# A linear-attention block on one core: q with tokens on partitions, the denominator summed on VectorE

**Trace summary.** One profiled execution on the slowest core, in us unless ns is written; L12 is line 12 of the kernel. 1 busy time (PEld: TensorE's weight loads), 2 busy tenths in 40 slices (PEclk: granted clock), 3 DMA queues, 4 the chain that ended last, 5 costly groups with the idle time before them and its releaser, 6 DMA issues.

```text
span 207.4 us, 3521 instructions
## 1 busy us (share of the span) xinstructions
PE 193.6 (93%) x1364; PEld 180.1 (87%) x1364; DVE 140.3 (68%) x291; ACT 114.4 (55%) x208; POOL 25.2 (12%) x28
## 2 busy tenths in 40 slices
PE   7789999999999999999998999978999999999960
PEld 7679999999998888899888898858898999999950
DVE  0678939796746683755595579389574935935993
ACT  3358679776345853822792397879496634522110
POOL 3000220407003000000030030002030200200311
PEclk9999999999999999999999999996999999999998
DMA  4945889680000000000000000000000001102022
GB/s 163 393 147 173 313 312 384 248 277 31 0 3 0 0 0 3 0 0 0 3 0 0 2 3 0 0 2 3 0 0 0 3 0 51 54 0 101 2 104 101
DMA packets 5344, 14.91 MB, mean 72 GB/s; under 512 B 720, under 2 KB 1104, under 8 KB 5328
## 3 DMA queue, kind: packets, MB, share of 16 engines
q1 hardware_dynamic: 4896, 14.29, 19.3%
q10 hardware_dynamic: 432, 0.39, 0.6%
HBM read 12.59 MB, written 2.10 MB: 71 GB/s over the span
## 4 chain that ended last, share of the span: by engine, by line
PE 71%; DVE 10%; ACT 7%; issue 5%; DMA 3%; POOLq 1%; POOL 1%; ACTq 0%; DVEq 0%
PE ps L256 15%; PE ps L258 15%; PE ps L257 15%; PE ps L309 3%; PE ps L435 3%; PE ps L388 3%; PE ps L392 3%; PE ps L390 3%; DMA ws_sb<-ws 3%; PE ps L352 2%; PE ps L412 2%; PE ps L280 2%; DVE wtok L1127 2%; PE ps L276 1%; PE ps L287 1%
## 5 line engine op out<-in xcount | busy, mean ns | idle before, releaser
L620 ACT ACTIVATE xhi_ring<-x_ring 128x512 fp32r<-128x512 f32 (+1 forms) x36 | 27.1, 769 | 4.0 <-DMA x_ring<-x 3.3
L256 PE MATMUL ps<-wtok_hi,xhi_ring 128*128 128x256 f32 x96 | 27.6, 287 | 0.0
L257 PE MATMUL ps<-wtok_hi,xlo_ring 128*128 128x256 f32 x96 | 27.2, 283 | 0.0
L258 PE MATMUL ps<-wtok_lo,xhi_ring 128*128 128x256 f32 x96 | 27.1, 283 | 0.0
L1165 DVE TENSOR_TENSOR xlo_ring<-x_ring,xhi_ring 128x512 fp32r<-128x512 f32 x16 | 11.0, 689 | 15.6 <-ACT xhi_ring L620 15.6
L753 ACT ACTIVATE x_ring<-ps,vecs 128x512 f32<-128x512 f32 x16 | 11.0, 686 | 18.8 <-PE ps L258 18.8
L620 ACT ACTIVATE xn_hi<-ps 128x512 fp32r<-128x512 f32 x24 | 13.1, 592 | 14.6 <-PE ps L309 14.5
L257 PEld LDWEIGHTS ps<-wtok_hi,xlo_ring 128*128 128x128 f32 x96 | 18.4, 192 | 0.0
L258 PEld LDWEIGHTS ps<-wtok_lo,xhi_ring 128*128 128x128 f32 x96 | 18.4, 192 | 0.0
L256 PEld LDWEIGHTS ps<-wtok_hi,xhi_ring 128*128 128x128 f32 x96 | 18.4, 192 | 0.0
L256 PE MATMUL ps<-c_hi,xhi_ring 128*128 128x256 f32 x64 | 18.0, 281 | 0.0
(11 more groups left out here) (139 smaller groups left out, 536.9 us busy)
## 6 DMA issues: line engine op xcount, KB each, us to landing
x_ring<-x SPq DMA_DIRECT2D x15, 512.0 KB, 5.2
out<-h SPq DMA_DIRECT2D x8, 256.0 KB, 2.1
wtok<-conv_w SPq DMA_DIRECT2D x2, 512.0 KB, 4.2
wtok<-qkv_w SPq DMA_DIRECT2D x1, 768.0 KB, 7.1
x_ring<-x SPq DMA_DIRECT2D x2, 256.0 KB, 4.2
k<-freq SPq DMA_DIRECT2D x1, 512.0 KB, 8.1
x_ring<-chan SPq DMA_DIRECT2D x1, 512.0 KB, 3.8
v<-w SPq DMA_DIRECT2D x1, 384.0 KB, 5.7
```

The source lines that it names most:

```text
L256: nc.tensor.matmul(bank_ap, w_hi, m_hi_, start=first, stop=False)
L257: nc.tensor.matmul(bank_ap, w_lo, m_hi_, start=False, stop=False)
L258: return nc.tensor.matmul(bank_ap, w_hi, m_lo_, start=False, stop=last)
L620: nc.scalar.activation(dst, src, ACT.Copy).then_inc(done, 1)
```

**Timings so far.**

| what | value |
|---|---|
| time, median of 3 runs | 210.52 us (209.66 to 210.82) |
| the profiled execution: its own time, span | 209.15 us, 207.4 us |
| granted TensorE clock, mean | 0.988 |
| busy: PE, weight loads, DVE, ACT, POOL | 93%, 87%, 68%, 55%, 12% |
| PE busy from 62 to 105 us (attention, first half) | 43.00 of 43 us |
| PE busy from 105 to 123 us, from 123 to 142 us | 16.97 of 18 us, 16.68 of 19 us |
| PE busy from 142 to 190 us (conv) | 47.84 of 48 us |
| PE busy from 190 us to the end | 10.25 of 17 us |

**Computes.**

```python
h = einsum('bhid,oi,od->bho', x, weighted_sum, weight)           # B=4, N=512 tokens, C=256
x = layernorm(h)
qkv = einsum('bnc,fc->bnf', rmsnorm(x, scale1), qkv_w)           # 16 heads of 16 channels
q, k = phi(q), phi(k)                                            # phi(t) = exp(-0.5 * t * t)
kv = einsum('bhnd,bhne->bhde', k, v)
z = 1.0 / (einsum('bhnd,bhd->bhn', q, k.sum(2)) + 1e-06)
out = einsum('bhnd,bhde,bhn->bhne', q, kv, z)
x = x + gamma * (einsum('bnc,oc->bno', out, proj_w) + proj_b)    # "x1" in the kernel
hdd = gelu(einsum('bnc,hc->bnh', rmsnorm(x, scale2), conv1_w) + conv1_b)
h = h + x + gamma * (einsum('bnh,ch->bnc', hdd, conv2_w) + conv2_b)
h = h + real(ifft(fft(layernorm(h)) @ w_sparse)) + bias          # "ffn" in the kernel
```

**Change tried.** q is made with tokens on partitions, by matmuls of 256 columns that have xn as the weight operand, in place of matmuls of 512 columns that have the weights there. The denominator's matmuls are gone: TensorE turns the column of k sums into rows that repeat over all partitions (`spread_ksum`), VectorE multiplies them into q and sums over the 16 channels of each head, and scales q by the reciprocal there. The expansion of z and its transpose are gone; TensorE transposes the scaled q instead (`q_turn`), and its two parts are split out of PSUM. v is copied out of PSUM by ScalarE instead of VectorE. `h_bias` and `h_plus_x1` of all batches stand in the conv stage, and some orders change.

```diff
-        q = wtok[:, :, :].rearrange("p a n -> p (a n)").rearrange("p (r c n) -> p r c n", r=2, c=CH)
+        q = wtok[:, :, :].rearrange("p a n -> p (a n)").rearrange("p (r t n) -> p r t n", r=2, t=TT)
...
-                for c in range(CH):
-                    if j < TT:
-                        rows = slice(j * P, (j + 1) * P)
+                if j < TT:
+                    rows = slice(j * P, (j + 1) * P)
+                    for c in range(CH):
                         nc.tensor.matmul(ps[:, bank, :], xn_hi[:, b, c, rows], qkv_hi[:, c, C:3 * C],
                                          start=(c == 0), stop=False)
                         nc.tensor.matmul(ps[:, bank, :], xn_hi[:, b, c, rows], qkv_lo[:, c, C:3 * C],
                                          start=False, stop=False)
                         mm = nc.tensor.matmul(ps[:, bank, :], xn_lo[:, b, c, rows], qkv_hi[:, c, C:3 * C],
                                               start=False, stop=(c == CH - 1))
-                    else:
-                        o = slice((j - TT) * P, (j - TT + 1) * P)
-                        mm = split_mm(ps[:, bank, :], qkv_hi[:, c, o], qkv_lo[:, c, o], xn_hi[:, b, c, :],
-                                      xn_lo[:, b, c, :], c == 0, c == CH - 1)
+                if j >= TT:
+                    for t in range(PAIR):
+                        rows = slice((PAIR * (j - TT) + t) * P, (PAIR * (j - TT) + t + 1) * P)
+                        for c in range(CH):
+                            mm = split_mm(ps[:, bank, t * C:(t + 1) * C], xn_hi[:, b, c, rows], xn_lo[:, b, c, rows],
+                                          qkv_hi[:, c, 0:C], qkv_lo[:, c, 0:C], c == 0, c == CH - 1)
...
-            def denominators(b):
-
...
+            def spread_ksum(b):
+
                 if b == 0:
                     pe.wait_ge(h_ready, PAIRS * B)
                 else:
-                    pe.wait_ge(den_ready, b)
-                for t in range(TT):
-                    for c in range(CH):
-                        col = (t * CH + c) * HPH
-                        mm = nc.tensor.matmul(ps[:, DEN_BANK, col:col + HPH], q[:, b % 2, c, t * P:(t + 1) * P],
-                                              ksum_masked[:, c, :], start=True, stop=True)
-                mm.then_inc(den_done, 1)
-
-            def z_channels(b):
-
-                pe.wait_ge(zx_ready, b + 1)
+                    pe.wait_ge(qk_ready, b)
+                for c in range(CH):
+                    mm = nc.tensor.transpose(ps[:, KSUM_BANK, c * P:(c + 1) * P], ksum[:, c:c + 1].to_broadcast([P, P]),
+                                             ident[:])
+                mm.then_inc(ksum_spread, 1)
+
+            def q_turn(b):
+
+                pe.wait_ge(qz_ready, b + 1)
                 if b == 0:
                     pe.wait_ge(xnlo_ready, PAIRS * B)
                 else:
                     pe.wait_ge(x1_ready, TT * b)
-                for c in range(CH):
-                    for t in range(TT):
-                        mm = nc.tensor.transpose(ps[:, Z_BANKS[c], t * P:(t + 1) * P],
-                                                 zx[:, (t * CH + c) * P:(t * CH + c + 1) * P], ident[:])
-                mm.then_inc(zt_done, 1)
+                for p in range(PAIRS):
+                    turn(Z_BANKS[p], q[:, b % 2], p).then_inc(qt_done, 1)
 
...
             def attention(b):
                 pe.wait_ge(glo_ready, b + 1)
-                pe.wait_ge(qzlo_ready, b + 1)
                 for t in range(TT):
+                    pe.wait_ge(qzlo_ready, PAIRS * b + t // PAIR + 1)
...
                 kv(b - 1)
                 qkv(b, 2)
                 kv_turn(b - 1)
-                denominators(b - 1)
+                spread_ksum(b - 1)
                 if b >= 2:
                     attention(b - 2)
                 qkv(b, 3)
                 kv_proj(b - 1)
-                z_channels(b - 1)
                 qkv(b, 4)
+                q_turn(b - 1)
                 qkv(b, 5)
             kv(3)
             xt2(0)
+            kv_turn(3)
+            spread_ksum(3)
             attention(2)
-            kv_turn(3)
-            denominators(3)
             conv1(0, 0)
             kv_proj(3)
             conv1(0, 1)
             xt2(1)
-            z_channels(3)
             conv1(0, 2)
             conv1(0, 3)
+            q_turn(3)
             conv1(1, 0)
+            conv1(1, 1)
             attention(3)
-            conv1(1, 1)
             conv2(0, 0)
...
+            def v_copy(b, t):
+                if b == 0 and t == 0:
+                    act.wait_ge(uv_ready, 2 * 2)
+                bank = QKV_BANKS[((TT + CH) * b + t) % 4]
+                copy(v[:, b % 2, t, :, 0:P], ps[:, bank, C:2 * C].rearrange("p (c n) -> p c n", c=CH), v_ready)
+
...
-                copy(qz_hi[:, b % 2], q[:, b % 2], qzhi_ready)
+                for p in range(PAIRS):
+                    act.wait_ge(qt_done, PAIRS * b + p + 1)
+                    if b >= 2:
+                        act.wait_ge(attn_done, PAIRS * (b - 1))
+                    copy(qz_hi[:, b % 2, :, pair_cols(p)], turned(Z_BANKS[p]), qzhi_ready)
 
...
             for b in range(1, B):
-                k_square(b, 0)
-                k_square(b, 1)
-                k_square(b, 2)
-                z_expand(b - 1)
-                k_square(b, 3)
+                for t in range(TT):
+                    k_square(b, t)
+                    v_copy(b, t)
                 g_split(b - 1)
                 k_exp(b)
+                q_square(b, 0)
                 qz_split(b - 1)
-                if b >= 2:
-                    square_sum2(b - 2)
-                q_square(b, 0)
                 q_square(b, 1)
                 q_exp(b)
                 if b >= 2:
+                    square_sum2(b - 2)
                     normalize2(b - 2)
             xn2_split(0)
             gelu(0, 0)
-            z_expand(3)
+            g_split(3)
             gelu(0, 1)
-            g_split(3)
             xn2_split(1)
             gelu(0, 2)
+            square_sum2(2)
+            gelu(0, 3)
             qz_split(3)
-            gelu(0, 3)
-            square_sum2(2)
+            normalize2(2)
             gelu(1, 0)
...
-                for c in range(CH):
-                    last = nc.vector.tensor_scalar(ksum_masked[:, c, :], headmask[:, 0:P:DH], kv_ps[:, c, P:P + 1],
-                                                   None, ALU.mult)
-                last.then_inc(kvm_ready, 1)
+                nc.vector.tensor_copy(ksum[:], kv_ps[:, :, P]).then_inc(kvm_ready, 1)
 
...
+            def denominators(b):
+
+                dve.wait_ge(ksum_spread, b + 1)
+                dve.wait_ge(q_ready, b + 1)
+                nc.vector.tensor_tensor(qk[:], q[:, b % 2], ps[:, KSUM_BANK:KSUM_BANK + 1, 0:C].to_broadcast([P, TT, C]),
+                                        ALU.mult).then_inc(qk_ready, 1)
+                dve.wait_ge(qk_ready, b + 1)
+                nc.vector.reduce_sum(den[:], qk[:].rearrange("p t n -> p (t n)").rearrange("p (h d) -> p h d", d=DH),
+                                     axis=mybir.AxisListType.X).then_inc(densum_ready, 1)
+                dve.wait_ge(densum_ready, b + 1)
+                nc.vector.tensor_scalar(den[:], den[:], DEN_EPS, None, ALU.add).then_inc(den_ready, 1)
                 dve.wait_ge(den_ready, b + 1)
-                if b >= 1:
-                    dve.wait_ge(zx_ready, b)
                 nc.vector.reciprocal(z[:], den[:]).then_inc(z_ready, 1)
 
             def scale_q(b):
-                dve.wait_ge(zt_done, b + 1)
-                nc.vector.tensor_tensor(q[:, b % 2], q[:, b % 2], ps[:, Z_BANKS[0]:Z_BANKS[1] + 1, :],
+                dve.wait_ge(z_ready, b + 1)
+                qh = q[:, b % 2].rearrange("p t n -> p (t n)").rearrange("p (h d) -> p h d", d=DH)
+                nc.vector.tensor_tensor(qh, qh, z[:].unsqueeze(2).to_broadcast([P, TT * CH * HPH, DH]),
                                         ALU.mult).then_inc(qz_ready, 1)
 
             def qz_lo_split(b):
-                dve.wait_ge(qzhi_ready, b + 1)
-                nc.vector.tensor_tensor(qz_lo[:, b % 2], q[:, b % 2], qz_hi[:, b % 2].bitcast(F32),
-                                        ALU.subtract).then_inc(qzlo_ready, 1)
+                for p in range(PAIRS):
+                    dve.wait_ge(qzhi_ready, PAIRS * b + p + 1)
+                    nc.vector.tensor_tensor(qz_lo[:, b % 2, :, pair_cols(p)], turned(Z_BANKS[p]),
+                                            qz_hi[:, b % 2, :, pair_cols(p)].bitcast(F32),
+                                            ALU.subtract).then_inc(qzlo_ready, 1)
 
...
             for b in range(1, B):
-                v_copy(b, 0)
-                v_copy(b, 1)
+                if b >= 2:
+                    qz_lo_split(b - 2)
                 kv_mask(b - 1)
-                v_copy(b, 2)
                 kvt_out(b - 1)
-                reciprocals(b - 1)
+                denominators(b - 1)
```

(84 more changed lines are left out.)

**Effect.** The edit saved 3.2% of the run time.

The changed kernel takes 203.16 us (median of 4 runs, 202.43 to 203.77), the kernel before 210.67 us in the same comparison; the ratio is 0.9682, 95% interval 0.9635 to 0.9729: 3.2% or 6.7 us faster. One of the four executions of the kernel before, of 213.64 us, was in a slower state and is left out of the ratio, so the gain is taken from the ratio and not from the medians. The profiled execution took 202.43 us, with a span of 200.7 us against 207.4 us.

A forecast was written before the change was run, and what follows sets the result against it. The prediction took TensorE to bound the kernel where the change acts, so matmul time removed comes off almost one for one: 210.5 - 5.4 + 2 = 207.1 us. It predicted 207.0 us, 8 times in 10 between 203.8 and 210.5 us.

The forecast's parts named there:

- the main term: TensorE's stream: the denominator's matmuls go, 1.70 us per batch, and come off the end almost one for one.
- the term for what is given back: Waits of TensorE in batch 1's iteration and at the conv stage's entry: 2 us added to the time.
- The sum of matmul time: TensorE, per batch: 1.70 - 0.22 - 0.12 = 1.36 us less; over four batches 5.4 us.
- The turn of the k sums: TensorE, per batch: two transposes of the k sums come in, at 0.22 us.
- the narrower q: TensorE, per batch: q's 12 matmuls (2.76 us) become 24 of 256 columns (2.88 us).
- the transposes of q: TensorE, per batch: they replace as many transposes of z, at no difference.
- one wait of about 1 us in the iteration of batch 1: TensorE may wait about 1 us for scaled q there, with no attention to fill VectorE's time.
- the chain from product to scaled q: VectorE: product, sum, reciprocal and scaling, about 4.5 us from the k sums to scaled q.
- The three passes over 1024 elements: VectorE: two passes for product and sum, one for the scaling, each estimated at 1.2 us.
- the wait of 1.9 us at the entry to the conv stage: TensorE's wait for q's split stays or grows by about 1 us; ScalarE has split and squares between GELUs.
- The prediction's sum: Whole kernel: 210.5 - 5.4 + 2 = 207.1 us.
- The strongest way to end slower: ScalarE and VectorE cannot hold the shorter iteration; batch 3's attention starts late: 213 us; chance of slower 0.10.

**Why the prediction was right in direction and too small.**

The prediction gave 207.0 us, a gain of 3.5 us, in a range from 203.8 to 210.5 us. Measured were 203.16 us, a gain of 6.7 us by the ratio, just under the lower end of the range; taken off the 210.5 us that the prediction started from, 6.7 us give 203.8 us, the lower end itself. The direction and the main term were right; the term for what is given back was wrong, and the clock was not in the sum.

**The main cause of the gain is the time of the denominator's small matmuls on TensorE.** TensorE bounds these stages: in the kernel before it was busy for 68.07 of the 71.43 us from the first kv to the first conv2. Per batch 16 passes of 8 columns took 1.70 us of its stream, 6.83 us in all. With only these matmuls cut to 2 passes per batch in the kernel before, and all else left as it was, the kernel took 202.76 us, as fast as the whole change. With only these matmuls put back into the changed kernel, unused, it took 207.73 us, 4.6 us more. In either pair of traces the matmuls are worth 4.9 us between the first kv and the first conv1, where the granted clock is 1.00 in all four.

**The sum of matmul time was right.** It was put at -5.4 us: the denominator away, two transposes of the k sums in, q in twice as many matmuls of half the columns. By steps from start to start it measured -6.83 + 0.55 + 0.71 + 0.2 = -5.4 us. The turn of the k sums was cheaper than put (0.14 us and not 0.22 us), the narrower q dearer (0.17 us per batch and not 0.12 us), the transposes of q dearer than those of z by 0.2 us in all where no difference was put, and these offset each other.

**Right as well: one wait of about 1 us in the iteration of batch 1.** There is no attention there to cover product, sum, reciprocal and scaling on VectorE; TensorE waited 1.08 us for the scaled q, and the chain from product to scaled q took 4.5 us, as put. The three passes over 1024 elements took 1.209, 1.220 and 1.224 us, as estimated at 1.2 us. The Trainium skill's "VectorE: DVE Perf Modes", in its perf-mode tier table, has fp32 tensor_tensor and tensor_reduce both at the 1x rate; the trace agrees in that either took 1.22 us.

**The step that failed: that the wait of 1.9 us at the entry to the conv stage stays or grows by about 1 us, and with it that 2 us are given back in all.** That wait, for the split of q ahead of the last attention, is gone: one more conv1 stands ahead of that attention now, and q needs no expansion of z through ScalarE (which of the two did more was not tried). The waits for VectorE's mask of kv, 1.4 us before, which the prediction left in place without a reason, are gone too; with v copied by VectorE again one of 1.73 us stands there, and with h + x1 at its old place one of 1.0 us. New, beside the 1.08 us for the scaled q, are 2.07 us at the first conv1 and 0.94 us at a later one. These two make 3.0 us, about what the prediction gave the entry in all, but they stand at other matmuls and end another chain, so that this size agrees is luck. All waits together grew by 0.8 us, and not by 2 us.

What the prediction left out is the clock: behind the old wait TensorE's granted clock fell to a mean of 0.63, and the last attention took 4.43 us; without a wait there it took 2.85 us at full clock, 1.58 us less. From the first conv1 to the first conv2 the changed kernel takes 15.06 us against 17.72 us, 2.66 us less: 1.58 us by the clock, 0.97 us because the longest wait there is 0.94 us and not 1.91 us, and 0.1 us in small steps. It takes exactly as long with the denominator's matmuls put back, where the change still kept 2.5 us of its gain. So the gain in the traces is 4.93 us for the matmuls, less 0.80 us that the other parts of the change cost up to the first conv1, plus 2.66 us at the entry: 6.79 us. The prediction's sum left 3.4 us; of the 3.4 us that it lacks, 1.3 us are the waits put too large, 1.6 us the clock and about 0.5 us small steps.

How much of the clock's share belongs to the change stays open. Executions of one kernel differ in it: two of four of the changed kernel have a span of 202.0 us at a mean clock of 0.986 and 0.981, the two others 200.7 and 200.8 us at 0.993 and 0.997. With only the denominator's matmuls cut in the kernel before, the profiled execution has the stretch at the lower clock and spans 202.6 us, and the three others span 200.9 to 201.1 us at 0.995 to 0.998. And as that kernel took 202.76 us and the changed one 203.16 us, it is not shown that the other parts of the change gain anything beyond what cutting the matmuls alone brings.

**The new wait at the entry has a plain chain.** ScalarE, VectorE and TensorE there, in the changed kernel (start, duration, engine, line, operation, and in brackets the wait and what ended it):

```profile
121.21 1.71 ACT L736 ACTIVATE x_ring<-u,r 128x256 f32<-128x256 f32 x4 [1.12 <-POOL r L911]
122.82 1.05 ACT L615 ACTIVATE xn_hi<-ps 128x512 fp32r<-128x512 f32 x2
...
123.43 1.29 DVE L1148 TENSOR_TENSOR xn_lo<-ps,xn_hi 128x512 fp32r<-128x512 f32 x2 [4.35 <-ACT xn_hi L615]
...
124.77 0.50 PE L256 MATMUL ps<-xn_hi,c_hi 128*128 128x512 f32 x1 [2.07 <-DVE xn_lo L1148]
```

The normalization of an older batch waits 1.12 us for its scale from GpSimd and stands ahead of the split that the first conv1 needs. In the kernel before, TensorE was still busy with the last batch's denominator at that point. So that batch's 1.70 us bought a wait: with the matmuls put back, the first conv1 waited 0.33 us and not 2.07 us, the last batch's cost nothing, and only the three batches ahead paid, 4.93 us.

**The strongest way to end slower, as the prediction had it, was that ScalarE, with v's copies, would not hold the shorter iteration.** It did not happen, and the reverse held: with v copied by VectorE again the kernel took 206.21 us, 3.1 us more than the changed one. VectorE's mask of kv then stood behind copies that waited for ScalarE, and in batch 3's iteration began 4.5 us after the kv matmuls did, and not 2.0 us. The move of v is thus worth 3.1 us in the changed order. The move of h + x1 into the conv stage is worth nothing: with it undone the kernel took 202.68 us.

**What to carry to other kernels.**

Where TensorE's stream bounds a stage, look for matmuls with few columns and a weight operand of their own: here one of 8 columns cost nearly as much per pass (0.106 us) as one of 256 columns (0.12 us). Work on the same data on an engine with idle time can replace them even if it is longer, as VectorE's product and sum of 2.4 us per batch did for 1.70 us of matmuls. Such time comes off the end only up to the next wait, so look ahead for the stage in which another engine becomes the last one; here that took back the gain of one batch in four. When work moves to an engine whose program has a fixed order, ask what the instructions behind it will wait for, and not only whether the engine has time.

**What the runs showed of the hardware.**

A pass of 8 columns steps by 1.70 / 16 = 0.106 us, nearly as much as one of 256 columns (0.12 us), and a matmul of 64 columns with one weight operand, 2 passes, took 0.15 us in all where it stood in place of the small ones. The Trainium skill's "TensorE: Matmul & The Clock Gate", under LDWEIGHTS, puts a weight load at the number of its columns over 1.2 GHz, however many rows it has; for 128 columns that makes an estimate of 0.107 us. The step of 0.106 us per pass agrees with it, though no run here varied the weights alone.

A wait of 1.91 us was followed by a fall of the granted clock in the kernel before; a wait of 2.07 us was not in the profiled execution of the changed kernel, where the 3.5 us behind it ran at 1.00. With v copied by VectorE again, a wait of 2.07 us at the same place was followed by 3.5 us at a mean of 0.55. So in these traces the length of a wait alone does not tell whether the clock falls.
